# A zero fill in pieces, an earlier tile load, four product banks and a moved low rank product in a state space layer on eight cores

**Trace summary.** The page is one execution under the profiler, slowest core; times in us unless marked ns, Lnnn a source line. Parts: engine busy times, 40 slices in busy tenths (PEclk is TensorE's granted clock), DMA queues, the critical chain, the costliest instruction groups (busy, mean ns, idle before and its releaser), DMA issues.

```text
span 3798.7 us, 56237 instructions; the slowest of 8 cores (3787.2 to 3798.7 us)
## 1 busy us (share of the span) xinstructions
PE 3627.9 (96%) x22075; PEld 1945.6 (51%) x22330; DVE 1739.1 (46%) x3583; ACT 1006.5 (26%) x1214; POOL 152.1 (4%) x228
## 2 busy tenths in 40 slices
PE   4589799999999999999999999999999999999999
PEld 4356455555555555555555555444444444444444
DVE  5245366777777777777777777510000110011111
ACT  4233234434444334344344343310000000000000
POOL 0000000000000000000000000000000000000000
PEclk8789899999999999999999999999999999999999
DMA  9655566677777777777777776677456745455552
GB/s 251 130 127 145 116 128 140 140 157 160 153 161 160 154 155 159 159 158 155 156 163 153 158 156 154 143 149 173 90 97 147 168 111 134 118 127 126 119 134 61
DMA packets 161650, 545.50 MB, mean 144 GB/s; under 512 B 17074, under 2 KB 60098, under 8 KB 124002
## 3 DMA queue, kind: packets, MB, share of 16 engines
q0 software_dynamic: 30832, 255.43, 40.4%
q1 hardware_dynamic: 121330, 277.96, 23.9%
q10 hardware_dynamic: 9216, 8.39, 0.7%
HBM read 726.79 MB, written 69.73 MB: 210 GB/s over the span
## 4 chain that ended last, share of the span: by engine, by line
PE 88%; DVE 3%; ACT 3%; DMA 2%; issue 2%; SPq 1%; DVEq 0%; ACTq 0%
PE bank L326 62%; PE bank L1158 22%; DMA xt<-x_win 1%; SPq L78 1%; DVE bst L369 1%; PE bank L975 1%; DVE cacc L513 1%; ACT xh L379 1%; PE bank L905 1%; DMA nr<-scr_n 1%; PE bank L930 1%; PE bank L981 1%; PE bank L1083 0%; ACT lbc L897 0%; DMA xt<-x_oth 0%
## 5 line engine op out<-in xcount | busy, mean ns | idle before, releaser
L326 PE MATMUL bank<-xn,wr 128*128 128x512 bf16 (+5 forms) x13813 | 2592.9, 344 | 66.0 <-ACT hbc L442 48.2
L326 PEld LDWEIGHTS bank<-xn,wr 128*128 128x128 bf16 x13984 | 1347.5, 98 | 1164.2 <-issue 75.1
L1158 PE MATMUL bank<-nr,wo 128*128 128x512 bf16 x4014 | 884.6, 381 | 15.9 <-issue 8.0
L1158 PEld LDWEIGHTS bank<-nr,wo 128*128 128x128 bf16 x4096 | 401.3, 98 | 499.3 <-issue 18.6
L1171 DVE TENSOR_TENSOR tmpo<-bank,gl 128x512 f32<-128x512 f32 x64 | 44.3, 692 | 1174.3 <-PE bank L1158 1149.6
L513 DVE SCALAR_TENSOR_TENSOR cacc<-hbc,convw_sb,cacc 128x1048 f32<-128x1048 f32 (+5 forms) x240 | 315.7, 1315 | 25.4 <-DVE cacc L513 0.5
L945 DVE SCALAR_TENSOR_TENSOR stt<-stt,eal,bank 128x64 f32<-128x64 f32 x896 | 211.6, 277 | 48.7 <-DVE stt L945 1.9
L892 DVE TENSOR_SCALAR dd<-lbc,nacs 128x128 f32<-128x128 f32 x1024 | 206.0, 282 | 0.0
L78 POOL DMA_DIRECT2D wr<-w_in_s x145 | 109.0, 753 | 2225.9 <-PE bank L326 2208.6
L517 ACT ACT_TABLE_LOAD x72 | 92.4, 1283 | 364.8 <-DVE cacc L513 354.8
L442 ACT ACTIVATE hbc<-bank 128x349 f32<-128x349 f32 (+7 forms) x240 | 107.6, 451 | 287.8 <-PE bank L326 287.8
(11 more groups left out here) (117 smaller groups left out, 1505.7 us busy)
## 6 DMA issues: line engine op xcount, KB each, us to landing
wr<-w_in_s POOLq DMA_DIRECT2D x145, 1024.0 KB, 12.3
lbc<-scr_acs SPq DMA_DIRECT2D x64, 1024.0 KB, 5.8
wo<-w_out_s POOLq DMA_DIRECT2D x32, 2048.0 KB, 15.5
wr<-w_ffn_s POOLq DMA_DIRECT2D x32, 1024.0 KB, 10.3
xt<-x_win SPq DMA_DIRECT2D x9, 2048.0 KB, 18.5
xt<-x_oth SPq DMA_DIRECT2D x8, 2048.0 KB, 12.8
gcb<-scr_G SPq DMA_DIRECT2D x64, 256.0 KB, 3.6
gcb<-scr_C SPq DMA_DIRECT2D x64, 256.0 KB, 4.3
```

The lines of the kernel that those rows point to most:

```text
L326: f = lambda e, k=k, last=last: e.matmul(pb[:, 0:n], wsb[:, k * 128:(k + 1) * 128], xn[:, k * W + c0:k * W + c0 + n], start=(k == 0), stop ...
L1158: f = lambda e, k=k: e.matmul(pb[:, :], wo[o % 3][:, k * 128:(k + 1) * 128], nrm(k, hf * 512, 512), start=(k == 0), stop=(k == 63), skip_g ...
```

**Starting point.**

| | us |
|---|---|
| median of 3 runs (lowest to highest) | 3798.04 (3797.23 to 3803.11) |
| the profiled execution, its own time | 3800.32 |
| its span, slowest core (core 2) | 3798.7 |
| spans of the eight cores | 3787.2 to 3798.7 |
| TensorE busy on core 2 | 3627.9 (96%) |
| VectorE busy | 1739.1 (46%) |
| ScalarE busy | 1006.5 (26%) |

**Reference program.**

```
xn = _layernorm(x)
# Mamba2
gate, hBC, dt = jnp.split(xn @ in_proj_w.T, ...)
hBC = _silu(conv(hBC, conv_w) + conv_b)          # hs, Bx, Cx
dt = softplus(dt + dt_bias)
Gm = einsum('bclhn,bcshn->bclsh', Cc, Bc)
y = chunked_scan(hs, dt, A, Bc, Cc) + D * hs
xr = y * silu(gate); xr = group_rms_norm(xr) * norm_weight
s = xr @ out_proj_w.T
# dense branch
q = xn[:, 611:-1, :].mean(axis=1)
routing = softmax(q @ router_W.T + router_b)
t = einsum('bsd,erd->bser', xn, A)
g = base(xn) + einsum('bser,eor,be->bso', t, B, routing) * 2.0
x = x + s * _silu(g)
```

**Patch.** The zero fill becomes eight stores of an eighth each, put at steps 30 to 114. The other half's first tile is loaded right behind the own tiles, its sum moves from step 14 to 17, and the other sums move three steps later as well. From B2 to the end of the stage, products go to four banks in turn. The slab of the low rank product is multiplied after C7, inside the stage, evicted to `hbc`, stored to memory, loaded again in the last main block and scaled there by the router's weights. The router runs inside C7's last step, the last product of B and C inside the low rank product. At the join TensorE waits for VectorE alone.

```diff
         slabs = [w_in_s[144]]
         for g in range(8):
             slabs += [w_in_s[128 + g], w_in_s[136 + g]]
+        slabs.append(a_s)
         for b in range(NB):
             slabs += [w_in_s[64 + b], w_in_s[b]]
-        slabs.append(a_s)
...
-        group_free = [None, None]
+        group_free = {0: None, 1: None}
         groups = [0]
+        mains = [0, 1]
...
-            p = groups[0] % 2
+            p = mains[groups[0] % len(mains)]
...
+        oth_ld = pxt[0].go(SY, xt[0][:, :], x_oth[0:128, :], xt_free[0])
         evict_tile(8)
...
-        z_st = pz.go(SY, scr_n0.rearrange("n (j c) -> n j c", j=64),
-                     zer[:, :].rearrange("n (o c) -> n o c", o=1).broadcast_to((128, 64, 128)), c_v)
...
-        oth = list(range(8))
-        pending, loaded = [], []
+        oth = list(range(1, 8))
+        pending, loaded = [], [(10, 0, oth_ld)]
...
+        def router():
+
+            s = V.op(lambda e: e.tensor_copy(q_sb[:, :], bank[7][:, 0:32]), PE.now())
+            PE.wait(s, c_ld)
...
+        def zero_state(j):
+            pz.go(SY, scr_n0[:, j * 1024:(j + 1) * 1024].rearrange("n (j c) -> n j c", j=8),
+                  zer[:, :].rearrange("n (o c) -> n o c", o=1).broadcast_to((128, 8, 128)), c_v)
...
-        other_load()
         put(6, other_stats)
         put(9, other_norm)
-        put(14, other_sum)
+        put(17, other_sum)
         for j in range(7):
             put(22 + 20 * j, other_load)
             put(35 + 20 * j, other_stats)
             put(38 + 20 * j, other_norm)
-            put(43 + 20 * j, other_sum)
+            put(46 + 20 * j, other_sum)
+        for j in range(8):
+            put(30 + 12 * j, zero_state, j)
+        put(167, router)
+        put(173, g_products, 7)
         for g in range(1, 8):
+            if g == 2:
+
+                mains += [3, 4]
+                group_free[3], group_free[4] = tb_free
...
-        g_products(7)
-        bc_all = [bc["b"], bc["g0"], bc["g1"], bc["c"]]
-        for left in sorted(side):
-            for fn, args in side.pop(left):
-                fn(*args)
-        q_pe = PE.now()
+
+        def take_lora(ci, pb, tok):
+            t = A.op(lambda e: e.activation(hbc[:, ci * 512:(ci + 1) * 512], pb[:, :], AF.Copy), tok, hb_free[0])
+            bc["t%d" % ci] = ptl.go(SY, scr_t[:, ci * 512:(ci + 1) * 512], hbc[:, ci * 512:(ci + 1) * 512], t)
+            return t
+        run(slab(HALVES, take_lora))
+        assert not side
+        del mains[2:]
+        bc_all = [bc["b"], bc["g0"], bc["g1"], bc["c"], bc["t1"]]
...
-        first_part = [V.now(), A.now(), PE.now(), *bc_all, eal_ld, acs_st, z_st, pxt[0].now(), pxt[1].now()]
-        for q in (V, A, PE, SY):
+        first_part = [V.now(), A.now(), PE.now(), *bc_all, eal_ld, acs_st, pz.now(), pxt[0].now(), pxt[1].now()]
+        PE.wait(V.now())
+        for q in (V, A, SY):
             q.wait(*first_part)
...
+        def lora_load():
+            tk["t1"] = ptl.go(SY, t1[:, :], scr_t, bc["t1"], tk["gcb_use"][0])
+
+        def lora_scale():
+            tk["t2"] = V.op(lambda e: e.tensor_scalar(t2[:, :], t1[:, :], rc_sb[:, 0:1], None, ALU.mult),
+                            tk["t1"], rt["rc_ld"])
+
+        put(63 * SPB + 14, lora_load)
+        put(63 * SPB + 19, lora_scale)
```

More of the change, by code:

```diff
@@ L128, in build_nc @@
     scr_rt = scratch("scr_rt", [1, 8], F32)
+    scr_t = scratch("scr_t", [128, T], F32)
     scr_n0 = scratch("scr_n0", [128, INTER], F32)
@@ L236, in build_nc @@
         gst = [at(f"gst{i}", 512, BF16, Z + 16384 + 1024 * i) for i in range(4)]
+        t1 = at("t1", T, F32, Z + 16384)
         t2 = at("t2", T, BF16, Z + 20480)
@@ L584, in window_flag @@
             fl["pe"] = tok
-        pBt, pGt, pCt = port("Bt"), [port("Gt0"), port("Gt1")], port("Ct")
+        pBt, pGt, pCt, ptl = port("Bt"), [port("Gt0"), port("Gt1")], port("Ct"), port("tl")
         bc = {"b": None, "g0": None, "g1": None, "c": None, "bt": tr_free[0], "b_pe": None, "bt_pe": None}
@@ L641, in g_products @@
             bc["b_pe"] = tok
+        def router():
+            s = V.op(lambda e: e.tensor_copy(q_sb[:, :], bank[7][:, 0:32]), PE.now())
+            PE.wait(s, c_ld)
+            for k in range(32):
+                f = lambda e, k=k: e.matmul(bank[7][0:1, 64:72], q_sb[:, k:k + 1], rwt_sb[:, k * 8:(k + 1) * 8],
+                                            start=(k == 0), stop=(k == 31), skip_group_check=True)
+                tok = PE.op(f) if k == 31 else PE.mute(f)
+            s = V.op(lambda e: e.scalar_tensor_tensor(rt_sb[0:1, :], bank[7][0:1, 64:72], 1.0 / QWIN, rb_sb[0:1, :],
+                                                      ALU.mult, ALU.add), tok)
+            s = V.op(lambda e: e.tensor_reduce(rm_sb[0:1, 0:1], rt_sb[0:1, :], axis=AX.X, op=ALU.max), s)
+            s = V.op(lambda e: e.tensor_scalar(rm_sb[0:1, 0:1], rm_sb[0:1, 0:1], -1.0, None, ALU.mult), s)
+            s = A.op(lambda e: e.activation(rt_sb[0:1, :], rt_sb[0:1, :], AF.Exp, bias=rm_sb[0:1, 0:1]), s)
+            s = V.op(lambda e: e.reduce_sum(rm_sb[0:1, 1:2], rt_sb[0:1, :], axis=AX.X), s)
+            s = V.op(lambda e: e.reciprocal(rm_sb[0:1, 2:3], rm_sb[0:1, 1:2]), s)
+            s = V.op(lambda e: e.tensor_scalar(rt_sb[0:1, :], rt_sb[0:1, :], rm_sb[0:1, 2:3], SCALING,
+                                               ALU.mult, ALU.mult), s)
+            prt = port("rt")
+            rt_st = prt.go(SY, scr_rt, rt_sb[0:1, :], s)
+            for r in range(8):
+                rt["rc_ld"] = prt.go(SY, rc_sb[16 * r:16 * (r + 1), 0:1],
+                                     scr_rt[0:1, r:r + 1].broadcast_to((16, 1)), rt_st)
+        rt = {}
+        def zero_state(j):
+            pz.go(SY, scr_n0[:, j * 1024:(j + 1) * 1024].rearrange("n (j c) -> n j c", j=8),
+                  zer[:, :].rearrange("n (o c) -> n o c", o=1).broadcast_to((128, 8, 128)), c_v)
         side = {}
@@ L681, in build_nc @@
             bc["c"] = pCt.go(SY, scr_C[g], cf_[:, 0:T], c_tok[0])
-        g_products(7)
-        bc_all = [bc["b"], bc["g0"], bc["g1"], bc["c"]]
-        for left in sorted(side):
-            for fn, args in side.pop(left):
-                fn(*args)
-        q_pe = PE.now()
-        flag_tok = fl["tok"]
[L691 to L709, removed]
@@ L838, in where_flagged @@
             q.todo.append(body)
+        z_st = pz.now()
         SY.wait(eh_tok, z_st)
@@ L857, in build_nc @@
         tk = {"y_pe": [None, None], "csdo": None, "em_v": None, "hs_use": [None, None], "gate_use": [None, None],
-              "xt_free": None, "st_free": [None, None], "y_free": [None, None], "stb": [None, None],
+              "xt_free": None, "st_free": [group_free[3], group_free[4]], "y_free": [None, None], "stb": [None, None],
               "sq_v": None, "acc_pe": None, "yg_a": [None, None], "yg_st": {}, "norm_st": {}, "rstd": None,
@@ L1072, in ffn @@
             bfl_ld = pbfl.go(GP, bfl[:, :], b_flat, *first_part)
[L1073 to L1080, removed]
             for o in range(32):
@@ L1084, in extra @@
                                                     t2[:, ci * 512:(ci + 1) * 512], start=False, stop=True,
-                                                    skip_group_check=True), bfl_ld, *tt)
+                                                    skip_group_check=True), bfl_ld, tk["t2"])
                 def take(ci, pb, tok, o=o):
```

**Predicted.** From 100 to 460 us TensorE was taken to set the pace but stand still for 85.3 us behind other engines. Savings of 28 + 14 + 12 + 5 = 59 us gave 3739 us, range 3722 to 3763.

**After the run.** Faster: a run takes 1.4% less time than it did.

The changed kernel takes 3746.95 us (median) against 3799.38 us for the kernel before on the same chip: a ratio of 0.9858, 95% interval 0.9838 to 0.9877, or 52.4 us less.

What follows compares the result with a forecast made beforehand.

Steps and rivals of the forecast that it cites:

- The first tile: Other half's first tile, queued behind the zero fill: loading it early with the fill in pieces saves 28 us.
- The row of 21.66 us: SyncE's queue before the other half's first tile: it works 21.66 us on the zero fill; the tile lands 11.70 us after.
- 8 us of pause: Left of the longest wait, 36.4 us, after the early tile: stats, normalization and a few queue delays, put at 8 us.
- the clock apart: TensorE's granted clock: fewer pauses at clock 0.5 to 0.8 should give another 5 us back.
- the 11.8 us that were to stay: Rest of TensorE's 48.2 us wait: hangs on the step-size chain, before four banks are allowed, and mostly stays.
- The fill in pieces: Zero fill in eight pieces: counted with the early tile in 28 us saved; adds some DMA work off the path.
- Later sums and more banks: Sums waiting 19.5 us for a normalization: three pieces of a product later and more banks, about 14 us saved.
- The moved low rank product: End of the stage: it now covers the router and last convolution, about 12 us saved, a few microseconds of waiting left.
- the low rank product is only moved: Step behind the 12 us at the end of the stage: the product is only moved, but now covers router and last convolution.
- The feared slower way: Router's chain ahead of last convolution, fill pieces delaying tile loads: eight ScalarE stalls of 12 us, about 3835 us; slower 0.02.

**Why the forecast was right in sum and off in two terms.**

The forecast was 59 us less and the kernel became 52.4 us faster (3799.38 to 3746.95 us; ratio 0.9858, 0.9838 to 0.9877). On the mean of the cores it was 55.6 us (3790.3 to 3734.7 us, mean spans, which take the cores at the kernel's usual clock in all executions; 56.7 in the profiled executions, from the start to the last output product). The main cause is the order of work around the other half's first token tile: its load stood behind the 4 MB zero fill in SyncE's queue, ScalarE waited for it, and TensorE for an eviction behind ScalarE. Loading that tile early, with nothing else changed, cut the stage between the own tiles and the main blocks from 350.8 to 316.0 us. The second cause is the four product banks: with two banks the changed kernel's stage took 321.1 us instead of 295.6.

By mean spans the parts add up: the tile early, 31.8 us less (3790.3 to 3758.5); the fill in pieces on top, 0.5 more (3759.0); later sums and more banks on top, about 26 less (3732.8); the moved product on top, 1.9 more (3734.7).

- **The first tile: 28 us forecast, 34.8 measured.** The mechanism was right. The row of 21.66 us that the forecast gave to the fill is that of the store behind it, but the fill was its cause: without the fill ahead, that store was issued in 0.42 us. The forecast left 8 us of pause and counted the clock apart, as 5 us over all terms. With the tile early alone, TensorE's wait behind evictions fell from 48.2 to 14.2 us on core 2, so beside the 11.8 us that were to stay only 2.4 were left. The 11.8 did stay: in the changed kernel 12.3 us are left, 11.7 of them before 200 us. The granted clock was 1.00 before the long pause (130 to 140 us, TensorE busy 8.27 us of 10) and 0.50 in it, that is 2.4 and 1.2 GHz. The Trainium skill's page "TensorE: Matmul & The Clock Gate" (Part 1) names the same two levels for a busy and an idle array, and the trace agrees, with 0.50 from 170 to 190 us, when no matmul ran.
- **The fill in pieces** was taken as part of the same saving. Alone it saves 20.0 us of the stage; beside the early tile nothing (317.4 against 316.0 us). It was one of two ways to take the same wait away.
- **Later sums and more banks: 14 us forecast, about 25 measured.** This term was mis-sized. It counted only the waits that carried the sums' name, 19.5 us. With two banks and later sums those waits vanished, and 37.1 us of waiting for evictions stood in their place (33.6 us for both kinds together with the sums at their old steps). The normalization on ScalarE blocks whatever TensorE needs next from ScalarE; what helped is not the later sum alone but two more banks to write into meanwhile. TensorE is then busy 49 of 50 us at clock 1.00. Four banks with the sums at their old steps were not run.
- **The moved low rank product: 12 us forecast, about nothing measured.** The step that failed is "the low rank product is only moved". With product and router put back, three executions took 3738.4, 3741.4 and 3756.4 us, the changed kernel 3743.3 to 3747.3 (mean spans 3732.8 and 3734.7). On die 1 the stage with the moved product was about 4.4 us longer, while the product itself takes 14.3 us (the time from the last gate to the dense branch is 23.2 us with it and 8.9 us without it or a wait). So it did cover about 10 us of pauses. But in its old place it covered another thing: the load of `b_flat`, the second factor of the low rank term, is issued where the dense branch begins and takes 13.4 us to land. With the product gone, TensorE waits 7.9 us for it on core 2 and 10.1 on core 5, and the branch itself takes 2.3 us longer. With that load issued early, the stretch from the last gate to the branch fell from 17.3 to 8.9 us and the branch from 452.9 to 451.0. The mean span was then 3722.2 us, 10.6 below the kernel with the product put back: freed of that wait, the move is worth nearly the 12 us of the forecast.
- **The feared slower way**, ScalarE blocked by every tile and a time of about 3835 us, didn't come: four waits for sums remain, 1.7 us in all. The router's chain ahead of the last convolution is there, and at the join TensorE still pauses 3.41 us on core 2, ahead of the first main product (a row of the chain that ended last, then TensorE's row in the timeline):

```profile
398.85 3.41 issue
```

```profile
402.26 13.42 PE L329 MATMUL bank<-xn,wr 128*128 128x384 bf16 x64 [3.41 <-issue]
```

In sum: 34.8 + about 25 instead of 28 + 14 + 5, and about 0 instead of 12. That is about 60 us counted by stages; the mean span shows 55.6, the slowest core 52.4. Two errors of opposite sign made the total come out, so that it lies this near is partly luck. The 3.2 us by which the own tiles took longer in the changed kernel's profiled execution (130.7 against 127.5) are not shown to come from the change: four other kernels with the same early load took 126.7 to 127.3 us there, and die 1 of a fifth 126.7.

**What to carry to other kernels.**

A wait is seldom worth only its own row: ask what the waiting engine has queued behind it. Where the engine that empties the product banks is held up by other work, try more banks; the later place for the consumer alone saved nothing here. Before a piece of work is moved as if it cost the same everywhere, look at which loads landed in its shadow at the old place. The Trainium skill's "DMA: Bandwidth & Descriptors" (Rules for kernel authors) says to issue a load early and wait for it late; both loads here agree, the first tile with 34.8 us of the stage and `b_flat` with 8.4 us at the dense branch.

**What the runs showed of the hardware.**

A store of 4 MB, written in runs of 512 bytes, was issued in 0.61 us, but SyncE's next transfer was held 21.66 us (21.72 in the kernel with the tile early), nearly as long as the fill took to land (26.9 us). With the fill cut up and nothing else changed, the same transfer took 0.42 us. So the hold shows in the row of the transfer behind, not in that of the fill. The Trainium skill's "DMA: Bandwidth & Descriptors" (Issuing engines are not separate DMA queues) calls the sequencer's time to start a transfer "usually small relative to the DMA itself"; for the 256 KB behind this fill the trace differs. Whether the number of runs or the bytes sets the hold wasn't tried. With the fill cut into eight, the longest row of a piece was 1.69 us on core 2, and the longest row right behind one was that of two stores behind the seventh; what held them wasn't tried:

```profile
295.75 6.42 SPq L78 DMA_DIRECT2D scr_G<-gstg  x2
```
